# A pairwise-product recommender kernel: the first 128 rows pass through w7 alone, the others join in staggered pairs

**Profile.** The page is one execution under the profiler, slowest core; times in us unless marked ns, Lnnn a source line. Parts: engine busy times, 40 slices in busy tenths (PEclk is TensorE's granted clock), DMA queues, the critical chain, the costliest instruction groups (busy, mean ns, idle before and its releaser), DMA issues.

```text
span 1146.0 us, 12573 instructions
## 1 busy us (share of the span) xinstructions
PE 935.9 (82%) x3730; PEld 698.8 (61%) x3730; DVE 774.0 (68%) x2720; ACT 261.1 (23%) x1029; POOL 422.8 (37%) x467
## 2 busy tenths in 40 slices
PE   1557565999999999999996999999999999941212
PEld 0235444777777777777774777777777777731211
DVE  4878625787586666434442698877998886489764
ACT  2554423031050140000000211030113020056543
POOL 7777777302614100000000533320623320089774
PEclk9777797999999999999997999999999999965555
DMA  8644549765665544444699579999998985999993
GB/s 256 207 119 118 144 125 285 250 214 197 202 235 184 182 163 166 136 144 167 235 389 362 218 294 383 381 387 365 367 388 354 379 326 175 389 426 428 426 427 127
DMA packets 81978, 307.01 MB, mean 268 GB/s; under 512 B 9455, under 2 KB 48901, under 8 KB 71670
## 3 DMA queue, kind: packets, MB, share of 16 engines
q1 hardware_dynamic: 72310, 275.48, 63.8%
q0 software_dynamic: 9600, 30.73, 9.5%
HBM read 303.20 MB, written 2.98 MB: 267 GB/s over the span
## 4 chain that ended last, share of the span: by engine, by line
PE 71%; POOL 13%; DMA 9%; DVE 3%; issue 3%; ACT 1%; SPq 0%; POOLq 0%; DVEq 0%; ACTq 0%
PE acc L935 62%; POOL stream L504 8%; PE xp L891 6%; DMA stream<-in_lab 6%; POOL stream L516 3%; DMA first<-h_plain 2%; DVE cross L610 1%; PE xp L912 1%; DVE junk L550 1%; DVE stream L670 1%; DMA stream<-in_pair,idx 1%; PE xp L994 0%; POOL raw L516 0%; PE acc L952 0%; PE xp L984 0%
## 5 line engine op out<-in xcount | busy, mean ns | idle before, releaser
L935 PE MATMUL acc<-raw,cross 125*128 125x300 f32 x2872 | 737.0, 418 | 27.5 <-DVE cross L610 27.5
L935 PEld LDWEIGHTS acc<-raw,cross 125*128 125x128 f32 x2872 | 547.7, 191 | 207.3 <-issue 30.5
L610 DVE SCALAR_TENSOR_TENSOR cross<-first,g,second 125x256 f32<-125x256 f32 x718 | 365.8, 531 | 256.2 <-PE acc L935 210.9
L516 POOL TENSOR_TENSOR stream<-stream,o 128x300 f32<-128x300 f32 x174 | 145.5, 871 | 495.4 <-DVE o L653 374.4
L504 POOL DMA_INDIRECT stream<-in_pair,idx x200 | 204.9, 1025 | 169.8 <-PE xp L891 109.0
L550 DVE SCALAR_TENSOR_TENSOR junk<-stream,wsc 128x300 f32<-128x300 f32 x400 | 168.6, 472 | 32.0 <-DMA stream<-in_pair,idx 31.9
L670 DVE CUSTOM_DVE_ANT_0 stream<-stream,xp 128x300 f32<-128x300 f32 x366 | 145.0, 461 | 13.0 <-DMA stream<-in_lab 12.8
L891 PE MATMUL xp<-stream,early 128*128 128x301 f32 x400 | 117.9, 450 | 36.8 <-DVE early L582 36.8
L891 PEld LDWEIGHTS xp<-stream,early 128*128 128x128 f32 x400 | 81.6, 206 | 69.5 <-DVE early L582 41.2
L789 ACT ACTIVATE stream<-stream 128x300 f32<-128x300 f32 x174 | 76.4, 441 | 132.8 <-POOL stream L516 132.8
L693 ACT ACTIVATE xp<-stream 128x300 f32<-128x300 f32 x200 | 84.8, 424 | 68.1 <-DMA stream<-in_pair,idx 61.8
(11 more groups left out here) (81 smaller groups left out, 360.2 us busy)
## 6 DMA issues: line engine op xcount, KB each, us to landing
raw<-in_w SPq DMA_DIRECT2D x120, 900.0 KB, 4.9
stream<-in_lab SPq DMA_DIRECT2D x54, 1500.0 KB, 12.0
second<-h_plain SPq DMA_DIRECT2D x60, 256.0 KB, 5.5
second<-h_copies SPq DMA_DIRECT2D x60, 256.0 KB, 5.8
early<-in_lab SPq DMA_DIRECT2D x9, 1500.0 KB, 11.2
spare<-in_lab SPq DMA_DIRECT2D x8, 1500.0 KB, 10.5
raw<-in_lab SPq DMA_DIRECT2D x6, 1500.0 KB, 24.9
first<-in_lab SPq DMA_DIRECT2D x3, 1500.0 KB, 25.8
```

The costliest lines, as they stand in the source:

```text
L516: ins = pool.tensor_tensor(sl, sl, o8[:, t % 2, :], ALU.mult)
L610: dve.scalar_tensor_tensor(cross[0:TP, x % CR, :], first[0:TP, h, k, :], g[0:TP, TR * r + k:TR * r + k + 1], second[0:TP, par, place, :], ...
L935: ins = pe.matmul(acc[:, 2 * h + s, 0:E], cross[0:TP, x % CR, s * P:(s + 1) * P], raw[0:TP, w % RAWS, cols], start=False, stop=n == TILES ...
```

**Starting point.**

| what | value |
|---|---|
| median of 3 runs | 1151.01 us (1148.67 to 1151.56) |
| the profiled execution's own time, and its span | 1147.82 us, 1146.0 us |
| PE busy | 935.9 us (82%) |
| DVE busy | 774.0 us (68%) |
| POOL busy | 422.8 us (37%) |
| ACT busy | 261.1 us (23%) |
| DMA moved | 307.01 MB, mean 268 GB/s |
| chain that ended last: PE, POOL, DMA | 71%, 13%, 9% |
| w7 products (L935) in that chain | 62% |
| w7 loads | 120 of 900.0 KB, 4.9 us to landing |
| read of a score's accumulator on DVE (L550) | 80 ns each, 400 of them |

**Task.**

```
e = stack([tbl_f[ids[:, f]] for f in range(50)], axis=1)       # 512 x 50 x 300
q1, q2 = attn_pool(e, w1, b1, w2), attn_pool(e, w3, b3, w4)    # 512 x 300 each
h = concat([q1, q2], 1) @ w5 + b5                              # 512 x 300
iu, ju = triu_indices(300, k=1)                                # 44850 pairs
cross = h[:, iu] * h[:, ju] * (v @ v.T)[iu, ju]
f7 = cross @ w7 + b7                                           # w7: 44850 x 300
out8 = concat([h @ w6 + b6, f7], 1) @ w8 + b8
z = einsum('bu,bku->bk', out8, label_embedding)                # labels: 512 x 200 x 300
y = relu(relu(concat([z, dense_ctx], 1) @ W_top1 + b_top1) @ W_top2 + b_top2) @ W_top3
```

**Patch.** The batch is treated as four parts of 128 rows, and w7 as 60 halves of six tiles. A visit is one w7 half with a range of parts. Only two groups (`AHEAD`) are pooled ahead; then part 0 passes alone through halves 0 to 33, parts 0 and 1 through 34 to 59, parts 1 and 2 through 0 to 33, part 2 alone through 34 to 37, parts 2 and 3 through 38 to 59, and part 3 alone through 0 to 37. That makes 158 visits, each of which loads its w7 half, instead of 120 loads. A narrow tile is 128 rows wide, a wide one 256. The remaining attention steps, the label chunks and the tower's steps are placed at tiles by a count of products done; `later(x, n)` is the tile n products behind tile x. The h factors of a visit are loaded in one transfer, four visits deep, from one DRAM tensor; the repeated rows of h are written from ScalarE's queue. Label chunks 0 to 55 use eight buffers and later ones eleven; before, the switch came at 40.

```
-HB = B // 2
-TILES = ROUNDS * TR - 1
+HALVES = 2 * ROUNDS
+JOIN, ALONE = 34, 38
+VISITS = ([(u, 0, 1) for u in range(JOIN)] + [(u, 0, 2) for u in range(JOIN, HALVES)] + [(u, 1, 3) for u in range(JOIN)]
+          + [(u, 2, 3) for u in range(JOIN, ALONE)] + [(u, 2, 4) for u in range(ALONE, HALVES)]
+          + [(u, 3, 4) for u in range(ALONE)])
...
+TILES = [(v, k) for v, (u, _, _) in enumerate(VISITS) for k in range(visit_tiles(u))]
...
+DONE = [max(x for x, (v, _) in enumerate(TILES) if VISITS[v][1] <= t < VISITS[v][2]) for t in range(BT)]
+
+def later(x, n):
+
+    return int(np.searchsorted(BEGUN, BEGUN[min(x, len(TILES))] + n))
...
+AHEAD = 2
...
+    for j in range(AHEAD, GROUPS):
+        for b in range(NB):
+            size = 9 if j < 2 * AHEAD else 11 if x < TH * JOIN - 8 else 6
+            for n in range(GN):
+                vector(x + n * size // GN, "score", j, b * GN + n)
+            x += size
...
+    for c in range(CHUNKS):
+        t = c // LC
+        x = later(x, 14 if c < 2 * LC else 22) if c % LC else max(later(DONE[t], 18), later(x, 14))
+        if t == BT - 1 or later(x, 8) >= len(TILES):
             return
...
+        LABELS_AT[x] = c
...
-                if w >= RAWS:
-                    sp.wait_ge(s_cf, tiles_through(w - RAWS))
+                if v >= RAWS:
+                    sp.wait_ge(s_cf, ENDS[v - RAWS])
+                r, s = divmod(VISITS[v][0], 2)
+                sp.dma_start(raw[:, v % RAWS, :], a["w7"][r, s]).then_inc(s_raw[v % RAWS], 16)
...
+                src = bass.AP(h_rows.tensor, row * B + lo * P, [[B, P], [(again - row) * B, 2], [1, (hi - lo) * P]])
+                sp.dma_start(second[:, v % RAWS, :, 0:(hi - lo) * P], src).then_inc(s_se[v % RAWS], 16)
...
-                dve.scalar_tensor_tensor(cross[0:TP, x % CR, :], first[0:TP, h, k, :], g[0:TP, TR * r + k:TR * r + k + 1],
-                                         second[0:TP, par, place, :], ALU.mult, ALU.mult).then_inc(s_cr, 1)
+                dve.scalar_tensor_tensor(chunks(cross[0:TP, x % CR, 0:(hi - lo) * P]), first[0:TP, lo:hi, k, :],
+                                         g[0:TP, TR * r + k:TR * r + k + 1],
+                                         chunks(second[0:TP, v % RAWS, again, 0:(hi - lo) * P]), ALU.mult, ALU.mult)\
+                    .then_inc(s_cr, 1)
...
-                for s in range(2):
-                    ins = pe.matmul(acc[:, 2 * h + s, 0:E], cross[0:TP, x % CR, s * P:(s + 1) * P],
-                                    raw[0:TP, w % RAWS, cols], start=False, stop=n == TILES - 1, skip_group_check=True)
+                for t in range(lo, hi):
+                    ins = pe.matmul(acc[:, t, 0:E], cross[0:TP, x % CR, (t - lo) * P:(t - lo + 1) * P],
+                                    raw[0:TP, v % RAWS, n * E:(n + 1) * E], start=False, stop=x == DONE[t],
+                                    skip_group_check=True)
```

More of the change, by code:

```diff
@@ L40, with visit_tiles @@
 CR = 8
+WIDE = 3 * P
+def visit_tiles(u):
+    return TH - (u == HALVES - 1)
+TILES = [(v, k) for v, (u, _, _) in enumerate(VISITS) for k in range(visit_tiles(u))]
+ENDS = np.cumsum([visit_tiles(u) for u, _, _ in VISITS]).tolist()
+BEGUN = np.concatenate([[0], np.cumsum([VISITS[v][2] - VISITS[v][1] for v, _ in TILES])])
+FIRST_VISIT = [min(v for v, (_, lo, hi) in enumerate(VISITS) if lo <= t < hi) for t in range(BT)]
+DONE = [max(x for x, (v, _) in enumerate(TILES) if VISITS[v][1] <= t < VISITS[v][2]) for t in range(BT)]
+def later(x, n):
+    return int(np.searchsorted(BEGUN, BEGUN[min(x, len(TILES))] + n))
 GB = 64
@@ L82, in label_slot @@
 def label_slot(c):
-    if c < HALF:
+    if c < MORE:
         return c % SBUFS, c // SBUFS + 1
-    n, turn = (c - HALF) % TBUFS, (c - HALF) // TBUFS + 1
-    return n, turn + (HALF // SBUFS if n < SBUFS else 0)
+    n, turn = (c - MORE) % TBUFS, (c - MORE) // TBUFS + 1
+    return n, turn + (MORE // SBUFS if n < SBUFS else 0)
 def chunk_before(c):
@@ L97, in pool_rows @@
 def pool_rows(c):
[L99 to L116, removed]
-            return
[L118 to L133, removed]
@@ L136, in tensor_at @@
[L136 to L151, removed]
+    return 3 if c < MORE or c % 2 else 4
@@ new lines, with place_attention, vector, tensor @@
+AHEAD = 2
+VECTOR, TENSOR = {}, {}
+def place_attention():
+    def vector(x, *step):
+        VECTOR.setdefault(x, []).append(step)
+    def tensor(x, *step):
+        TENSOR.setdefault(x, []).append(step)
+    def weighed(x, j, b):
+        vector(x, "weights", j, b)
+        tensor(later(x, 4), "sum", j, b)
+    def divided(x, j):
+        vector(x, "rden", j, 0)
+        tensor(later(x, 8), "transpose", j, 0)
+        if j % 2:
+            tensor(later(x, 16), "h", j // 2, 0)
+    x = 0
+    for j in range(AHEAD, GROUPS):
[4 more added lines that the diff above has]
+            x += size
+            if j == AHEAD:
+                continue
+            if b == 0:
+                vector(x - 1, "max", j - 1, 0)
+            if b == 1:
+                weighed(x - 1, j - 1, 0)
+            if b in (2, 3):
+                weighed(x - 2, j - 1, 2 * b - 3)
+                weighed(x - 1, j - 1, 2 * b - 2)
+            if b == 4:
+                divided(x - 1, j - 1)
+    j = GROUPS - 1
+    vector(later(x, 4), "max", j, 0)
+    for b in range(NB):
+        weighed(later(x, 10 + 6 * b), j, b)
+    divided(later(x, 50), j)
@@ new lines, with place_labels @@
+place_attention()
+H_AT = {t: min(x for x, steps in TENSOR.items() if ("h", t, 0) in steps) for t in range(1, BT)}
+LABELS_AT = {}
+def place_labels():
+    x = 0
+    for c in range(CHUNKS):
+        t = c // LC
+        x = later(x, 14 if c < 2 * LC else 22) if c % LC else max(later(DONE[t], 18), later(x, 14))
+        if t == BT - 1 or later(x, 8) >= len(TILES):
+            return
+        LABELS_AT[x] = c
+place_labels()
+LABEL_X = {c: x for x, c in LABELS_AT.items()}
+CHAIN, TOWER = {}, {}
@@ new lines @@
+for t in range(BT - 1):
+    CHAIN[later(DONE[t], 4)] = (t, 0)
+    CHAIN[later(DONE[t], 9)] = (t, 1)
+for t in range(BT):
+    for half, steps in enumerate(((0, 1), (2, 3, 4, 5))):
+        c = LC * t + LC // 2 * (half + 1) - 1
+        if c in LABEL_X:
+            for n, step in enumerate(steps):
+                x = later(LABEL_X[c], 24 + 12 * n)
+                if t == 0:
+                    x = max(x, later(DONE[1], 60 + 24 * half + 12 * n))
+                if x < len(TILES):
+                    TOWER[x] = (t, step)
@@ L164, in sem, with chunks @@
             return ctx.enter_context(nc.semaphore(name))
+        def chunks(ap):
+            return ap.rearrange("p (c b) -> p c b", b=P)
         stream = sb("stream", [P, SLOTS, EW])
@@ L170, in build @@
         rflat = raw[:, :, :].rearrange("p s n -> p (s n)")
[L171 to L174, removed]
+        first = sb("first", [P, BT, TR, P])
+        flat0, flat1 = (first[:, 2 * n:2 * n + 2, :, :].rearrange("p t k n -> p (t k n)") for n in range(2))
+        second = sb("second", [P, RAWS, 2, WIDE])
+        cross = sb("cross", [P, CR, WIDE])
         early = sb("early", [P, 2 * EC * E + STS * GN * P])
@@ L224, in build @@
         z = sb("z", [P, 2, K])
-        zT = sb("zT", [KZ, 2, P])
-        h1T = sb("h1T", [P, 4, P])
-        h2T = sb("h2T", [P, 2, P])
+        zT = qT[0:KZ, 0, :, :]
+        h1T = chunks(wsc[:, :, :].rearrange("p a n -> p (a n)")[:, 0:4 * P])
+        h2T = chunks(q_sb[:, 0:2 * P])
         wt3 = sb("wt3", [P, 2])
@@ L243, in build @@
         s_raw = [sem(f"w7_loaded_{n}") for n in range(RAWS)]
[L244 to L248, removed]
+        s_hp = [sem(f"h_plain_written_{n}") for n in range(BT)]
+        s_hc = [sem(f"h_copies_written_{n}") for n in range(BT)]
+        s_fi = [[sem(f"first_factors_loaded_{n}_{m}") for m in range(5)] for n in range(BT)]
+        s_se = [sem(f"second_factors_loaded_{n}") for n in range(RAWS)]
         s_lab = [sem(f"labels_loaded_{n}") for n in range(TBUFS)]
@@ L294, in build @@
         s_y = sem("y_ready")
-        h_plain = nc.dram_tensor("h_plain", (2, HD, HB), F32, kind="Internal").ap()
-        h_copies = nc.dram_tensor("h_copies", (2, REP, DG, HB), F32, kind="Internal").ap()
+        h_rows = nc.dram_tensor("h_rows", (ROWS, B), F32, kind="Internal").ap()
         engines = ctx.enter_context(nc.Block())
-        def chunks(ap):
-            return ap.rearrange("p (c b) -> p c b", b=P)
         def labels(c):
@@ L355, in _, with w7_load @@
                 sp.dma_start(brow[0:1, n, :], a[name].rearrange("(o e) -> o e", o=1)).then_inc(s_wa, 16)
-            def w7_half(w):
-                if w >= RAWS:
-                    sp.wait_ge(s_cf, tiles_through(w - RAWS))
[L361 to L368, removed]
+            def w7_load(v):
+                if v >= RAWS:
+                    sp.wait_ge(s_cf, ENDS[v - RAWS])
+                r, s = divmod(VISITS[v][0], 2)
+                sp.dma_start(raw[:, v % RAWS, :], a["w7"][r, s]).then_inc(s_raw[v % RAWS], 16)
@@ L370, in h_out @@
```

(267 more changed lines are left out.)

97 lines of the change are left out of this document (31 added, 66 removed).

**Predicted.** TensorE, waiting for pooling at the start, was taken to bound the middle: opening to 312 us, then 630, 27 and about 15 (984), plus 20 (1004), plus tail 102: 1106, about 1110 us as median; range 1075 to 1150 us.

**Outcome.** Change in run time: -3.2%.

The changed kernel takes 1113.2 us (median of 4 runs, 1111.66 to 1118.51) against 1151.28 us of the kernel before, a ratio of 0.9681 with a 95% interval of 0.9645 to 0.9717. It is 3.2% faster. The profiled execution spans 1112.1 us, 33.9 us less than before.

The account below looks back on a forecast made before the run.

Parts of the forecast that it names:

- Start of the products: First w7 product: fifty gathers in by about 62 us, the same 57 us behind them, so near 120 us, 64 us earlier.
- The opening: The 204 narrow tiles with pooling between: VectorE about 9.5 us a batch, TensorE 7.3 to 8.3; twenty batches end near 312 us.
- The rest of the loop: After the opening: products 630 us, sums 27, products and tower about 15, to 984 us; with 20 added, 1004 us.
- 20 us of allowance: Added to the loop for label chunks every 14 products instead of 16 and 1.0 MB per 3.1 us in the last 38 visits.
- 1,236 products left: TensorE's w7 products after the opening, at 0.51 us each, 630 us.
- Last product and tail: Products end near 1004 us, as before; the remaining 30 label chunks take 102 us, sum 1106 us.
- The 5 us that the forecast added between span and median: Whole kernel: the profiled span lies 5 us under the median, so 1106 us became about 1110 us.
- The split of the gain: Loop and tail: products end as before, near 1004 us, but 50 label chunks are done inside the loop instead of 39.
- The way to slower: Opening and last stage: opening ends near 345 us, last stage 40 us longer, kernel near 1165 us; chance of slower 0.09.

**Why the prediction was right.**

**Main cause.** The kernel is faster because w7 products begin 69 us sooner, when only 128 rows have been pooled, while TensorE had been waiting for pooling. Put back to four pooled groups, with the visits, label chunks and buffers of the change kept, the kernel took 1155.76 us against 1149.33 us for the kernel before: the gain is gone. The early start is worth 3.7 points, some 43 us; up to 7 us of that can be the denser placing of the pooling that came with putting it back. Ten label chunks inside the loop are worth 1.3 points, some 15 us, as the kernel with these ten behind the loop shows (1128.89 us). Without both, the rest of the change, the new order of visits above all, costs 1.4% (1166.78 us).

**Start of the products: right.** The forecast was 120 us, by moving the whole delay between the last gather and the first product forward; it was 114.6 us.

**The opening: mis-sized, 28 us too long, and led by the wrong engine.** The opening is the stretch in which 20 batches of five gathers are pooled between the 204 narrow tiles. The forecast let VectorE lead it: ten scores of 0.43 us plus their reads, mask products and 9 to 11 crosses of 0.35 us were added up to about 9.5 us a batch, and so 312 us for its end. It ended at 279.0 us, 33 us earlier, 5 us of which are the earlier start; a batch took 8.2 us. This timeline of VectorE in the opening of the kernel after (start us, length, what) shows why:

```profile
177.75 0.46 DVE L582 SCALAR_TENSOR_TENSOR junk<-stream,wsc 128x300 f32<-128x300 f32 x1
178.14 0.08 DVE L582 DVE_READ_ACCUMULATOR junk<-stream,wsc 128x1 f32 x1
178.14 0.47 DVE L582 SCALAR_TENSOR_TENSOR junk<-stream,wsc 128x300 f32<-128x300 f32 x1
178.53 0.08 DVE L582 DVE_READ_ACCUMULATOR junk<-stream,wsc 128x1 f32 x1
178.53 0.35 DVE L639 SCALAR_TENSOR_TENSOR cross<-first,g,second 125x128 f32<-125x128 f32 x1
178.80 0.46 DVE L582 SCALAR_TENSOR_TENSOR junk<-stream,wsc 128x300 f32<-128x300 f32 x1
```

A score starts 0.39 us after the one ahead of it and its read fits into that; a narrow cross takes 0.35 us but the next instruction starts after 0.27 us. Priced by starts, ten scores and ten crosses are 6.6 us and not the 8.6 us that were added up. TensorE, which the forecast had at 7.3 to 8.3 us a batch, was busy for 158.9 of the 164.4 us and VectorE for 150.2, so the two come out nearly level, and it is TensorE that is full.

**The rest of the loop: mis-sized, 39 us too short.** From the opening's end to the last product the forecast had 692 us with 20 us of allowance; it took 731 us. (Its count of 1,236 products left is four too many, 2 us.) The last 38 visits, of part 3 alone, take 150 us. With ten label chunks moved out of them they take 128 us and TensorE never waits there, so 22 us of the 39 are label chunks meeting narrow visits; the other 17 us were not traced one by one. With five sixths of that stage's w7 bytes left out it still took 139 us, so transfers are about half of the 22. The forecast had named the bytes (1.0 MB in 3.1 us) but allowed too little.

The other half the forecast did not have. Where the label chunks begin to run, GpSimd multiplies without a pause and the narrow crosses of VectorE beside it are slow (kernel after; start, length, what):

```profile
875.79 13.12 POOL L548 TENSOR_TENSOR stream<-stream,o 128x300 f32<-128x300 f32 x16
...
877.39 18.29 DVE L639 SCALAR_TENSOR_TENSOR cross<-first,g,second 125x128 f32<-125x128 f32 x22
...
910.92 2.57 DVE L639 SCALAR_TENSOR_TENSOR cross<-first,g,second 125x128 f32<-125x128 f32 x9
...
913.66 2.48 POOL L548 TENSOR_TENSOR stream<-stream,o 128x300 f32<-128x300 f32 x3 [17.30 <-DMA stream<-in_lab]
```

The 22 crosses beside GpSimd take 18.29 us, 0.83 us each. Once GpSimd waits for label loads (17.30 us, up to 913.66), nine crosses take 2.57 us, 0.29 us each, right behind label products of VectorE. TensorE needs 0.51 us for the one product of a narrow tile, 11.2 us for these 22, and so loses some 7 us here; a wide tile has two products, 1.02 us, and those cover a slow cross. From 875 to 925 us TensorE gets through 148 records of w7 products instead of the 186 without label chunks, and it is 148 also with the bytes left out. This was read from the traces; no run took GpSimd's share of the labels alone.

Smaller losses lie where a part ends and its labels begin. In the kernel after, at the end of part 0 (VectorE and GpSimd; start, length, what, idle before and what ended it):

```profile
494.72 0.47 DVE L671 COPY o<-acc 128x300 f32<-128x300 f32 x1 [6.56 <-PE acc L985]
...
495.27 13.28 POOL L548 TENSOR_TENSOR stream<-stream,o 128x300 f32<-128x300 f32 x15 [180.49 <-DVE o L671]
...
498.32 6.25 DVE L639 SCALAR_TENSOR_TENSOR cross<-first,g,second 125x256 f32<-125x256 f32 x7
```

VectorE follows a fixed order, so it stands for 6.56 us until TensorE has the part's projection, does a label chunk, and only then returns to the crosses; the lead of eight tiles is used up, and TensorE waits 1.7 us twice right after (until 507.9 and until 517.0 us). The trace shows this; it was not tested by a run.

**Last product and tail: right, the first by two errors that cancel.** The last product was forecast for 1004 us and ended at 1010; 33 us too much up to the end of the opening and 39 us too little behind it met there, which is luck. The tail was forecast at 102 us for 30 chunks and took 102.0. The 5 us that the forecast added between span and median were 1.1 us (1113.2 against 1112.1).

**The split of the gain: misread.** Since the products were to end about when they ended before, the forecast read the gain as eleven chunks moved out of the tail. That holds for the sum of the two traces and not for the cause. Moving ten chunks back out costs only 15 us, because the loop then ends 22 us sooner; and the products end nearly when they did (1010 against 1002.5 us) only because the early start pays for the added sums, for those 22 us and for the 30 us that the order of visits adds to the loop.

**The way to slower.** It was that narrow crosses cost as much as wide ones, and that the 38 extra w7 loads stretch the narrow visits to 4 us or more. In the opening a narrow cross took 0.34 us against 0.48 for a wide one, as forecast. The last stage came to 3.9 us a visit (150 us over 38), 22 us more than without label chunks and not the 40 us that the forecast feared, and only half of it by transfers. In the opening a visit takes 4.8 us (164.4 us over 34) because of the pooling between its tiles; at a DMA share of 0.89 TensorE stayed busy there.

**What to carry to other kernels.**

When the bottleneck engine waits for a whole half of the input at the start, let it begin on the smallest part that is ready, even at the price of reading weights again: here 38 more loads of 0.9 MB and 228 more tiles made the loop some 30 us longer and the kernel 17 us, and the start they made possible was worth some 43 us. Work moved out of a tail into a loop is only worth the difference of the two prices: ten chunks saved 37 us in the tail and cost 22 us in a stage that was nearly full of transfers and whose narrow tiles leave no room for slow crosses. Price a row of small VectorE instructions by the distance between their starts, not by their recorded lengths, and price it anew where GpSimd multiplies beside it.

**What the runs showed of the hardware.**

Crosses slow down while GpSimd multiplies label rows. A wide cross takes 0.483 us on average in the kernel before between 210 and 600 us, where no labels are worked on; in the timeline above of the kernel after at the end of part 0, with GpSimd multiplying from 495.27 us on, seven of them take 6.25 us, 0.89 us each. Narrow crosses, in the last stage, take 0.83 us each from start to start while GpSimd multiplies (from 877 us on) and 0.29 us while it waits (from 911 us on). The label products of VectorE, which read one operand from PSUM, keep their pace in the same stretch, as this line of the kernel after shows:

```profile
497.16 0.46 DVE L688 CUSTOM_DVE_ANT_0 stream<-stream,xp 128x300 f32<-128x300 f32 x1
```

The Trainium skill, page "SBUF — State Buffer", section "Who interferes with whom", says that a VectorE instruction with two SBUF inputs contends with a GpSimd instruction that reads SBUF, and one with at most one SBUF input, outside the two-port modes, does not. The trace agrees on both: 0.89 against 0.48 us for the cross, whose two tensors lie in SBUF, and 0.46 us for the label product.

The label loads of the tail run at 427 GB/s over whole slices of 27.8 us (slices 37 and 38 of the GB/s row). The Trainium skill, page "DMA: Bandwidth & Descriptors", section "Bandwidth", gives 435 GB/s as the ceiling of the fabric; the tail comes close to it, and the last stage, with mixed loads of 128 KB to 1.5 MB, runs at 382 GB/s with a DMA share of 0.98.
